# Selective-scan layers: seven instead of five of the second half's sixteen input products made by ScalarE in transposed form

## The diff under test

The table of states that ScalarE and TensorE produce for the second half gets seven entries instead of five, and some of the states and steps move. Nothing else is edited; every other function reads the table.

```diff
         GATE = 8
-        BACK = {3: 3, 6: 5, 8: 12, 11: 14, 14: 25}
+        BACK = {3: 3, 5: 5, 7: 6, 9: 12, 11: 14, 13: 17, 14: 25}
         back_of = lambda g: g % MC == 1 and g % NK // MC in BACK
         backs = lambda g: sum(1 for e in range(g + 1) if back_of(e))
```

## What the kernel has to compute

```python
xin, z = split(norm(h) @ in_w.T)
u  = silu(causal_conv(xin) + cb)
dtr, B, C = split(u @ xp_w.T)              # 8, 16 and 16 columns
dt = softplus(dtr @ dtp_w.T + dtp_b)
A  = -exp(A_log)
# for every channel d and state n, along the tokens t:
s[d, n, t] = exp(dt[d, t] * A[d, n]) * s[d, n, t-1] + dt[d, t] * u[d, t] * B[t, n]
y[d, t]    = sum_n s[d, n, t] * C[t, n] + u[d, t] * D[d]
h = (y * silu(z)) @ out_w.T
```

## Baseline

| what | value |
|---|---|
| median of three timed runs | 2606.21 us |
| the profiled execution: own time / span | 2605.17 us / 2603.4 us |
| busy in the whole span | PE 79%, DVE 75%, ACT 53%, POOL 49% |
| stretch 455 to 585 us, 130 us inside the scan layers: busy PE | 105.51 us |
| same stretch: DVE | 122.10 us |
| same stretch: ACT | 93.51 us |
| same stretch: POOL | 124.98 us |
| same stretch: granted TensorE clock, share of full speed | 0.95 |

### Profiler output for the unedited kernel

One profiled execution on the slowest core, in us unless ns is written; L12 is line 12 of the kernel. 1 busy time (PEld: TensorE's weight loads), 2 busy tenths in 40 slices (PEclk: granted clock), 3 DMA queues, 4 the chain that ended last, 5 costly groups with the idle time before them and its releaser, 6 DMA issues. The chain is left out here.

```text
span 2603.4 us, 33090 instructions
## 1 busy us (share of the span) xinstructions
PE 2050.4 (79%) x10471; PEld 1307.6 (50%) x10471; DVE 1948.8 (75%) x3702; ACT 1373.7 (53%) x2435; POOL 1265.9 (49%) x1177
## 2 busy tenths in 40 slices
PE   3888888878888873885898898688979989956653
PEld 1333333333333331773566666478857667744442
DVE  3899999999999997655888886457645544657777
ACT  4777777767777761222555554234434434523655
POOL 2999999999999996004755552100011111110001
PEclk8999999999999997878999999889879999979996
DMA  3444444444344440101000000010000000000000
GB/s 118 147 144 141 144 159 147 141 153 147 137 152 148 145 157 26 34 12 44 1 1 2 5 10 1 0 52 1 0 9 9 3 6 8 1 1 1 1 1 17
DMA packets 44250, 157.94 MB, mean 61 GB/s; under 512 B 3520, under 2 KB 5312, under 8 KB 43840
## 3 DMA queue, kind: packets, MB, share of 16 engines
q1 hardware_dynamic: 44096, 156.07, 17.7%
HBM read 153.96 MB, written 2.10 MB: 60 GB/s over the span
## 5 line engine op out<-in xcount | busy, mean ns | idle before, releaser
L581 POOL TENSOR_TENSOR m_hc<-m_h,m_rows 128x512 f32<-128x512 f32 x512 | 650.1, 1290 | 36.8 <-DVE m_h L524 24.7
L635 PE MATMUL m_ps<-m_hc,ident 128*128 128x512 f32 x1024 | 541.8, 638 | 85.4 <-POOL m_hc L581 67.0
L524 DVE TENSOR_TENSOR_SCAN m_h<-m_dA,m_ps 128x512 f32<-128x512 f32 x336 | 397.7, 1200 | 37.8 <-PE m_ps L651 33.8
L635 PEld LDWEIGHTS m_ps<-m_hc,ident 128*128 128x128 f32 x1024 | 182.0, 199 | 338.3 <-POOL m_hc L581 215.5
L601 ACT ACTIVATE m_dA<-m_dt,m_A 128x508 f32<-128x508 f32 x336 | 235.8, 713 | 73.1 <-DVE m_h L524 71.2
L571 POOL TENSOR_TENSOR m_dBu<-m_dtu,m_rows 128x512 f32<-128x512 f32 x176 | 230.4, 1309 | 2.8 <-POOLq L79 2.8
L524 DVE TENSOR_TENSOR_SCAN m_h<-m_ps,m_dBu 128x512 f32<-128x512 f32 x176 | 213.3, 1212 | 0.5 <-POOL m_dBu L571 0.4
L512 DVE TENSOR_TENSOR m_ps<-m_ps,m_rows 128x512 f32<-128x512 f32 x256 | 178.4, 697 | 16.4 <-PEq L79 3.9
L1203 POOL TENSOR_TENSOR cross_nullpart<-cross_prob,cross_nv 128x260 f32<-128x260 f32 x64 | 40.3, 631 | 299.5 <-DVE cross_osb L835 164.2
L1942 PE MATMUL q_ps<-q_junk,q_bits 128*128 128x256 bf16 x837 | 112.7, 283 | 78.1 <-DVE q_junk L1982 77.3
L812 ACT ACTIVATE cross_prob<-cross_prob 128x516 f32<-128x516 f32 (+1 forms) x96 | 60.7, 632 | 186.4 <-DVE cross_prob L854 186.4
(11 more groups left out here) (351 smaller groups left out, 4824.3 us busy)
## 6 DMA issues: line engine op xcount, KB each, us to landing
m_rows<-m_rows_dram SPq DMA_DIRECT2D x128, 1024.0 KB, 5.2
cross_ctq<-in_ctx SPq DMA_DIRECT2D x8, 512.0 KB, 4.2
w_W<-in_c_w SPq DMA_DIRECT2D x1, 3072.0 KB, 9.6
m_taps<-in_mamba_taps SPq DMA_DIRECT2D x4, 512.0 KB, 7.5
m_Wp<-in_mamba_w SPq DMA_DIRECT2D x4, 443.0 KB, 6.7
f_Wq<-in_f_w SPq DMA_DIRECT2D x2, 768.0 KB, 7.4
f_Wr<-in_f_w SPq DMA_DIRECT2D x2, 580.0 KB, 5.3
X<-in_x SPq DMA_DIRECT2D x1, 1024.0 KB, 4.9
```

Of the source, the lines that this page charges most:

```text
L524: dve.tensor_tensor_scan(h[:, g % H_SLOTS, :], decay_of(g), term_of(g), 0.0, ALU.mult, ALU.add).then_inc(q["scan_done"], 1)
L581: pool.tensor_tensor(hc[:, g % 6, :], h[:, g % H_SLOTS, :], row_of(g, 1), ALU.mult).then_inc(q["hc_done"], 1)
L635: pe.matmul(ps[:, g % MC, :], ident[:, :], hc[:, g % 6, :], start=(i < MC), stop=(i >= NK - MC)).then_inc(q["acc_done"], 1)
```

## Forecast, written ahead of the run

VectorE's chain of scans was taken as the bound. A 2.4 us slip less 0.5 us credit, net about 1.9 us in 15 passes, made 28 us; less a little for slack, 25 us slower: 2631 us, range 2594 to 2650.

## On the chip

New time over old: 1.0100, so slower.

The changed kernel took 2632.86 us (median of four runs, 2629.58 to 2636.35) against 2606.81 us of the kernel before in the same sessions: a ratio of 1.0100 with a 95% interval of 1.0087 to 1.0113, so about 26 us slower. The profiled execution took 2633.34 us; its span of 2631.6 us is 28.2 us longer than that of before (2603.4 us).

What follows compares the result with a forecast made beforehand.

Steps and rivals of the forecast that it cites:

- ScalarE's order: Scaling for state 7 at step 6 waits five microseconds for state 3's buffer, delaying the decay of step 11 behind it.
- The size of the slip: Decay of step 11 ready at 554.9 instead of 550.9, its scan started at 552.45: scan chain slips 2.4 us a pass.
- GpSimd's relief: Two products fewer on GpSimd, 2.6 us in a pass; credited about 0.5 us for dt*u reaching TensorE earlier at pass end.
- slack elsewhere: A little taken off the 28 us loss for GpSimd's slack elsewhere, giving 25 us slower.
- VectorE sets the pace: In the scan layers VectorE's chain of scans (122.1 of 130 us busy) sets the pace, though GpSimd is busiest.
- The way to the other side: State 3 turned back earlier, waits of ScalarE and VectorE vanish: 15 passes gain about 2 us each, 2576 us; faster 0.21.

## Looking back

### Why the prediction was right

**The main cause.** A pass takes 512 tokens through 32 scan steps, and the scaled tile has two buffers. The change is slower because ScalarE's scaling for state 7, put at step 6 of a pass, has to wait 5.25 us until TensorE has turned back state 3, which holds the buffer. The decay of step 11 stands behind that scaling in ScalarE's order, together with the Silu group and its table loads. VectorE's scan then waits 2.02 us for the decay in each of 14 passes, 28.3 us; the kernel lost about 26 us. With a third buffer for the scaled tile and all seven products kept it took 2605.04 us, and with only the step of that one scaling moved from 6 to 10 it took 2607.91 us (the kernel before: 2606.60 us in the same session). The kernel before with its five products, and only its scaling for state 8 moved from step 12 to step 6, where it has to wait for state 3 in the same way, took 2634.88 us.

**ScalarE's order as the cost: right.** The forecast read from the trace of before when ScalarE would reach the scaling and when the buffer would come free, and foresaw about five microseconds of wait; 5.25 us came. The Trainium skill, PSUM — Partial Sum Buffer, section Engine vs sequencer instructions, states that the queues of ScalarE, VectorE and GpSimd are strictly first in, first out. The trace agrees: in the 5.25 us up to 561.70 ScalarE ran neither of the two decays behind the scaling, though the scans that they follow had ended by 557.55 and 558.67 (556.34 plus 1.21, 557.47 plus 1.20).

**The size of the slip: a little too large.** The forecast was that the scan of step 11 slips by 2.4 us in a pass; it waited 2.02 us. The forecast put 8.46 us between the scan of step 7 and the end of the decay of step 11: the scaling's 1.26 us and 7.2 us for what follows it, elapsed time of the kernel before less ScalarE's idle time. In the changed kernel that distance is 8.09 us (from 561.76 to 569.13, plus 0.72 for one such decay). There ScalarE runs these instructions without a wait, and several start up to 0.1 us before the shown end of the one before (562.88 after 561.70 plus 1.28); where the trace of before has a wait between two of them, that overlap was not in the elapsed time. Step 11 also no longer needs the small instruction that zeroes the first columns of its bank, which took 0.11 us of ScalarE's time (550.11 to 550.22).

**GpSimd's relief worth about 0.5 us in a pass: not borne out.** The forecast credited that much, some 7.5 us in 15 passes, for the next pass's dt\*u product reaching TensorE earlier. It came no earlier, because VectorE's scans set its time. GpSimd waits for a scan three instructions ahead of the product and starts the product 4.03 us later before the change and 4.04 us later after it (4.03 and 4.04 us in the two other runs with seven products):

```profile
520.95 1.63 POOL L581 TENSOR_TENSOR m_hc<-m_h,m_rows 128x512 f32<-128x512 f32 x1 [0.69 <-DVE m_h L524]
...
524.98 1.26 POOL L380 TENSOR_TENSOR m_dtu<-m_dt,m_u 128x512 f32<-128x512 f32 x1
```

```profile
537.00 1.63 POOL L581 TENSOR_TENSOR m_hc<-m_h,m_rows 128x512 f32<-128x512 f32 x1 [0.68 <-DVE m_h L524]
...
541.04 1.25 POOL L380 TENSOR_TENSOR m_dtu<-m_dt,m_u 128x512 f32<-128x512 f32 x1
```

Where GpSimd has run out of work and waits for the scan, less work for it earlier in the pass brings nothing forward. With the third buffer, which takes the stand out and keeps GpSimd relieved, the kernel gained at most 0.17% by the interval, 4.4 us.

**The nearness of the total is partly luck.** The forecast added up 15 passes of 2.4 us, less 0.5 us in each and a little for slack elsewhere. Measured were 14 waits of 2.02 us, 28.3 us, without the credit. A loss put too high and a gain that did not come almost cancel. The one of the fifteen passes without such a wait is the first of the kernel, where the scaling for state 7 waited only 0.55 us. The small allowance for slack elsewhere has one visible part: after the last scan VectorE's wait for the last sums fell from 3.85 to 1.74 us, once in the kernel.

**VectorE sets the pace, not the busiest engine: right.** GpSimd was busy 124.98 of 130 us, VectorE 122.10. With the third buffer GpSimd had 40.6 us less of the second half's products to do, its idle time rose by 38.8 us, and the time stayed within 0.2% (ratio 0.9983 to 1.0002). The Trainium skill, Perfetto Trace Analysis, section Identifying the Most-Contended Engine, states that the engine with the highest occupancy is to be optimized first. Here the measurement decides otherwise: GpSimd, busy 96% of the stretch, was relieved to no effect that shows, and the scans of VectorE, busy 94%, had waited for its products only once in the scan layers of the kernel before, 0.4 us.

**The way to the other side**, in which GpSimd's relief lets TensorE turn state 3 back earlier and both waits vanish, did not occur. VectorE's wait for state 3 is 2.29 us before, 2.28 us after the change and 2.29 us in the two other runs with seven products. What TensorE waits for ahead of that turn-back is VectorE's output y of the pass before (0.68 us), and from there it works without a gap for 6.94 us before and 6.95 us after; GpSimd's relief shortens neither.

### What to carry to other kernels

When work moves to an engine with room to spare, ask at which point of its program order the new instruction stands, what it waits for there, and which instruction behind it is needed first; the room (ScalarE was busy 93.5 of 130 us) says nothing about that. In these runs a wait did harm by what was queued behind it: 64.0 us of such waits cost next to nothing (ratio 1.0006) with the scaling behind the Silu group, while one wait of 5.25 us in a pass in front of that group cost VectorE 28.3 us. And before relieving the busiest engine, look whether the engine that carries the chain ever waits for it.

### What the runs showed of the hardware

In the changed pass shown, ScalarE starts an activation 0.06 to 0.10 us before the shown end of the activation ahead of it (562.88 after 561.70 plus 1.28), while next to a table load nothing overlaps (565.51 after 564.22 plus 1.28). The shown durations from the scaling at 561.70 to the decay of step 11 sum to 8.33 us, and 8.15 us passed. GpSimd's products kept their duration when there were fewer of them: 1309 ns before, 1319 ns in the changed kernel and 1318 ns with the third buffer, so no speed came back from the emptier engine.
